# Vision tower: the patch weights move to another DMA queue and the position products move between the patch products

## The diff under test

The DMA of `wp` leaves the sync queue and is issued by the scalar engine between `pos_table` and `pos_w2`. The four `keep_warm` products that stood after the first position product now stand ahead of the wait for its table. The second position product goes behind the products of the second piece (ahead of the third), with its waits, and the first product into each part of a bank now has `start=True`.

```diff
         @block.sync
         def _(sp):
-            sp.dma_start(wp[:, :, :], I["wp"]).then_inc(dma["wp"], 16)
             for k in range(KB // 2):
                 sp.dma_start(patches[:, 2 * k:2 * k + 2, :], I["patches"][:, 2 * k:2 * k + 2, :]).then_inc(dma_x[k], 16)
...
             act.dma_start(pos_table[:, :], I["pos"]).then_inc(dma["pos"], 16)
+            act.dma_start(wp[:, :, :], I["wp"]).then_inc(dma["wp"], 16)
             act.dma_start(pos_w2, I["early"][0:D + 2, POS_W2_AT:POS_W2_AT + D]).then_inc(dma["pos_w2"], 16)
...
             pe.wait_ge(zeroed, 1)
             keep_warm(WARM["wait"])
+            keep_warm(WARM["patches"])
             pe.wait_ge(dma["pos"], 16)
             mm(bank[POS_BANK][0:D, 0:T], pos_w1, grid.rearrange("p (t b) -> p t b", b=B)[:, :, 0], start=True, stop=True).then_inc(pos_made, 1)
-            keep_warm(WARM["patches"])
-
-            pe.wait_ge(dma["pos_w2"], 16)
-            pe.wait_ge(zeroed, 2)
-            pe.wait_ge(pos_relu, 1)
-            for c, cols in enumerate(HALVES):
-                mm(bank[EMB_BANKS[c]][c * D:(c + 1) * D, HALVES[0]], pos_w2, pos_hid[:, cols], start=True, stop=False)
+
             pe.wait_ge(dma["wp"], 16)
             for k in range(0, KB, 2):
+                if k == 4:
+                    pe.wait_ge(dma["pos_w2"], 16)
+                    pe.wait_ge(zeroed, 2)
+                    pe.wait_ge(pos_relu, 1)
+                    for c, cols in enumerate(HALVES):
+                        mm(bank[EMB_BANKS[c]][c * D:(c + 1) * D, HALVES[0]], pos_w2, pos_hid[:, cols], start=False, stop=False)
                 pe.wait_ge(dma_x[k // 2], 16)
                 for c, cols in enumerate(HALVES):
                     for r in range(2):
                         last = mm(bank[EMB_BANKS[c]][r * D:(r + 1) * D, HALVES[0]], wp[:, k + r, :], patches[:, k + r, cols],
-                                  start=(k == 0 and r != c), stop=(k == KB - 2))
+                                  start=(k == 0), stop=(k == KB - 2))
```

## The computation

```python
patches = x.reshape(b, C, NP, P, NP, P)
patches = patches.transpose(0, 2, 4, 1, 3, 5).reshape(b, NP * NP, C * P * P)   # 512 tokens x 768
embedded = jnp.einsum('bnk,kd->bnd', patches, Wp) + bp                          # Wp: 768 x 64
pos = jax.nn.relu(xy @ W1 + b1) @ W2 + b2
return embedded + pos
```

## Where the time went without the edit

| what | value |
|---|---|
| median of 3 runs | 125.96 us (125.88 to 126.65) |
| the profiled execution: its own time, its span | 126.19 us, 124.4 us |
| TensorE busy | 115.5 us, 93% of the span |
| granted TensorE clock, mean | 0.998 of full |
| DMA share of the chain that ended last | 5%, all of it `wide<-in_patches` |
| DMA busy share and rate, 1.30 to 4.00 us | 0.77, 219 GB/s |
| the same, 4.00 to 6.00 us | 0.97, 347 GB/s |
| the same, 6.00 to 8.40 us | 1.06, 428 GB/s |

### Its profile

The page is one execution under the profiler, slowest core; times in us unless marked ns, Lnnn a source line. Parts: engine busy times, 40 slices in busy tenths (PEclk is TensorE's granted clock), DMA queues, the critical chain, the costliest instruction groups (busy, mean ns, idle before and its releaser), DMA issues.

```text
span 124.4 us, 2961 instructions
## 1 busy us (share of the span) xinstructions
PE 115.5 (93%) x980; PEld 58.5 (47%) x985; DVE 80.2 (64%) x192; ACT 61.8 (50%) x129; POOL 50.7 (41%) x100
## 2 busy tenths in 40 slices
PE   5998899898999999999999999999998989969992
PEld 2344799894452333333232332333233753848871
DVE  0007345546558459999987998698689788462242
ACT  4201723931696857477257527735666177241240
POOL 7807629996558656667866611101110000000000
PEclk9999999999999999999999999999999999999999
DMA  4999999999400126666756777535600000000001
GB/s 104 340 425 447 427 286 221 254 277 373 173 8 0 40 76 206 200 217 202 196 171 196 201 208 204 190 113 173 172 0 0 0 0 0 0 5 5 0 5 42
DMA packets 8546, 19.14 MB, mean 154 GB/s; under 512 B 2512, under 2 KB 2960, under 8 KB 8147
## 3 DMA queue, kind: packets, MB, share of 16 engines
q1 hardware_dynamic: 8368, 18.90, 48.1%
q10 hardware_dynamic: 163, 0.06, 0.2%
HBM read 18.69 MB, written 0.26 MB: 152 GB/s over the span
## 4 chain that ended last, share of the span: by engine, by line
PE 75%; DVE 13%; DMA 5%; issue 2%; SPq 1%; ACT 1%; DVEq 0%
PE banks L933 25%; PE banks L947 22%; PE banks L1066 6%; PE banks L841 6%; DMA wide<-in_patches 5%; DVE wide L735 3%; PE banks L987 2%; PE banks L886 2%; PE banks L903 2%; DVE stats L593 1%; DVE centred L598 1%; DVE mean_var L596 1%; DVE wide L698 1%; DVE wide L605 1%; PE banks L1046 1%
## 5 line engine op out<-in xcount | busy, mean ns | idle before, releaser
L519 ACT ACTIVATE hb<-banks,late 128x512 f32<-128x512 f32 x60 | 36.9, 687 | 22.6 <-PE banks L933 21.9
L933 PE MATMUL banks<-x_two,w_two 64*128 64x512 f32 x128 | 32.1, 616 | 0.3
L947 PE MATMUL banks<-hb,w2e 128*64 128x512 f32 x128 | 30.4, 603 | 0.0
L698 DVE SCALAR_TENSOR_TENSOR wide<-banks,b_t,room 128x512 f32<-128x512 f32 x31 | 23.1, 746 | 4.4 <-PE banks L947 4.4
L704 DVE TENSOR_TENSOR half<-half,wide 128x512 f32<-128x512 f32 x29 | 20.4, 703 | 1.0
L933 PEld LDWEIGHTS banks<-x_two,w_two 64*128 64x128 f32 x128 | 10.9, 185 | 19.5 <-issue 11.9
L947 PEld LDWEIGHTS banks<-hb,w2e 128*64 128x64 f32 x128 | 7.9, 136 | 20.8 <-ACT hb L519 10.8
L453 POOL COPY w_two<-w_experts 128x256 f32 x16 | 6.9, 436 | 22.4 <-PE banks L933 19.7
L453 POOL COPY w_own<-w_experts 128x256 f32 x27 | 12.0, 450 | 7.4 <-issue 6.5
L436 POOL TENSOR_TENSOR w_experts<-w_experts,ws_t 128x256 f32<-128x256 f32 x16 | 11.0, 730 | 2.4 <-DMA w_experts<-in_wr_t 2.4
L775 PE MATMUL banks<-zeros 128*128 128x512 bf16 x28 | 8.9, 435 | 1.6 <-POOL zeros L408 1.3
(11 more groups left out here) (177 smaller groups left out, 152.5 us busy)
## 6 DMA issues: line engine op xcount, KB each, us to landing
room<-gates_dram SPq DMA_DIRECT2D x64, 128.0 KB, 3.1
w_experts<-in_wr_t SPq DMA_DIRECT2D x1, 2048.0 KB, 14.3
w_two<-in_w SPq DMA_DIRECT2D x8, 256.0 KB, 10.2
w2e<-in_w2e SPq DMA_DIRECT2D x1, 2048.0 KB, 15.1
wide<-in_patches SPq DMA_DIRECT2D x3, 512.0 KB, 5.5
w_qkvg<-in_qkvg SPq DMA_DIRECT2D x1, 1024.0 KB, 8.4
late<-in_late SPq DMA_DIRECT2D x1, 620.5 KB, 9.3
wo_rows<-in_wo_diag SPq DMA_DIRECT2D x4, 64.0 KB, 14.0
```

What stands on the lines that cost most here:

```text
L519: A(hb[:, s % HELD, :], bank[Z_BANKS[s % QUAD]][:, :], ACT.Relu, bias=b1_t[:, expert_of(s):expert_of(s) + 1]).then_inc(h_relu, 1)
L698: V.scalar_tensor_tensor(prod[:, i % 2, :], bank[Y_BANKS[i % QUAD]][:, :], b2_t[:, i:i + 1], gates_sb[:, u, :], ALU.add, ALU.mult).then_in ...
L933: last = mm(bank[Z_BANKS[(2 * i + r) % QUAD]][:, :], w1_two[rows, i, :], x2_two[rows, :], start=True, stop=True)
L947: last = mm(bank[Y_BANKS[i % QUAD]][k * D:(k + 1) * D, :], w2e[:, k * E // 2 + i, :], hb[:, (2 * i + k) % HELD, :], start=True, stop=True)
```

## Timing with the edit

Change in run time: +2.8%.

The changed kernel is slower: 129.13, 129.80 and 130.09 us, against 125.88 to 126.65 us before. The ratio is 1.0276, 95% interval 1.0222 to 1.033, which is 3.5 us. (Some executions of either kernel are slower, the kernel before's at up to 131.5 us and one of the changed kernel's four at 137.13 us; the ratios here leave them out.) The profiled execution took 130.09 us, with a span of 127.7 us, 3.3 us longer than before, and a mean granted clock of 0.987.

The account below looks back on a forecast made before the run. The prediction took the embedding as the bound, set by the third patch piece with TensorE nearly as tight. Earlier pieces' gain was spent by weights at 5.8 us: 125.96 + 0.05, about 126.0 us, range 125.4 to 126.9 us.

Parts of the forecast that it names:

- the third patch piece sets the end and the rest hangs on the embedding: Start of the kernel: third piece lands at 8.41 us, embedding is done at 9.53 us, everything later follows that moment.
- the pieces land up to 0.45 us earlier: Patch DMAs on the sync queue: at best the third lands at 7.96 us, the first at 5.44 instead of 5.89 us.
- the weights land at 5.8 us: Weights on the scalar queue, issued at about 1.35 us: landing at 5.8 us spends the gain; break-even is 5.75 us.
- The prediction's adverse case: Scalar queue gets a small DMA share: weights at 7.2 us, embedding 1.45 us later, 127.4 us; slower by over 1%: 0.11.
- 28 records of TensorE need 0.135 us each: Embedding products: 24 patch and 4 position records make 3.78 us, all behind the weights and the first piece.
- the prediction's own sum: Embedding's end: 3.78 us of TensorE records after the weights or first piece; from 5.44 us it ends at 9.22 us.
- the second position table and the relu don't count: Embedding: the second position table has until the third piece, and the relu too, so neither adds time.

## Afterwards

### Why the prediction was wrong

The main cause of the outcome: the weights, moved to the scalar queue, landed 3.7 us later, which made the embedding 0.64 us late, and a later table of the sync queue, `late`, landed 0.65 us earlier. Together they put a long GpSimd multiplication 0.13 us ahead of a VectorE operation on the critical path (`xn`, the normalized tokens), which then took 1.29 instead of 0.30 us. During that stall TensorE idled 1.56 us, and its clock then fell to half, so that the projections took 7.13 instead of 5.46 us. With GpSimd's multiplication held back until the VectorE operation was done, the changed kernel went from 1.0276 to 1.0048 of the kernel before: 2.9 of its 3.5 us are this meeting and what follows from it. The reverse holds too: one GpSimd multiplication added to the kernel before, just ahead of `xn`, made `xn` take 1.32 us and the kernel 1.4 us slower. With the weights put back at the head of the sync queue, and the new order of the products kept, the kernel took 0.9992 of the time before.

**That the third patch piece sets the end and the rest hangs on the embedding.** The first half was right for the kernel before. The second, that the rest of the kernel hangs on the moment of the embedding, was the step that failed: the prediction moved everything behind the embedding by the same amount, and two terms of the measured time, 0.99 us of `xn` and 1.67 us of the projections, were not in its sum. GpSimd's work hung on two things, the embedding and the DMA of the late table, and with the first later and the second earlier its place against VectorE changed. The row to read was GpSimd's wait of 1.29 us for that table: it was the distance that kept two engines apart, on an engine nowhere near the critical path. Rows of `xn` and of that multiplication, 12.31 and 13.44 us, were in the trace and were not set against each other.

**That the pieces land up to 0.45 us earlier.** Right in sign, too small: the first landed at 4.6 instead of 5.9 us and the third at 7.7 instead of 8.4 us, with the weights no longer ahead of them. It was of no use, since the first product also needs the weights.

**That the weights land at 5.8 us.** They landed at 6.89 us, 5.54 us after their issue. The prediction's adverse case had 7.2 us, for a small share of the DMA engines. The trace shows first a wait and then a small share: no scalar-queue packet at all from 3 to 4 us, then 0.06 MB from 4 to 5 us and 0.13 MB from 5 to 6 us, of some 0.4 MB in each.

**That 28 records of TensorE need 0.135 us each, so that the end comes 3.78 us after the weights.** Too large: with all data there they took 2.84 us, 0.10 us each. The figure came from the time of eight records to the very end of the last, and the same reading put the end of the embedding before at 9.53 us, where the copy behind it began at 9.15 us. So the late weights cost 0.64 us, where the prediction's own sum would have given 1.1 us for a landing at 6.89 us. The weights later than estimated and the products quicker than estimated partly cancelled here, which is luck.

**That the second position table and the relu don't count.** Right: TensorE did not wait for either. With the old order and the weights on the scalar queue the kernel took 1.0414 of the time before: there TensorE stood idle 2.27 us until the second position table had landed behind the weights.

**The range.** Its upper end was 126.9 us. Without the meeting the changed kernel would have lain at about 126.6 us, 0.6 us above the forecast; the clock, the largest of the three terms, was not in the sum at all. What is shown of it: its mean was 0.987 or less in all four executions of the changed kernel. With the multiplication held back it was 0.996 or more in nine of ten. An added multiplication in the kernel before made the same 1.58 us gap, and the clock fell in one of four executions; with the same gap moved later (13.1 to 14.6 instead of 12.1 to 13.6 us) in three of four; with the earlier wait for the weights filled in the changed kernel, in one of four; with zero products in the gap itself, down to 0.26 us of idle time in the profiled execution, in one of four. The kernel before, with a gap of 0.57 us in its trace, had 0.987 in 7 of 33, so one of four is no sign of a cause. That the gap itself costs the clock is likely and not shown; whether it falls also depends on something these runs do not show.

### What to carry to other kernels

Before moving a DMA in a queue, list what every later transfer of that queue releases, and read the idle time of the side engines as distances: an operation held by a DMA for 1.3 us may be what keeps it out of another engine's way. Where a GpSimd operation on SBUF tensors can meet a VectorE operation with two SBUF inputs on the critical path, try ordering them by a semaphore; one wait on GpSimd, idle enough to bear it, took back 2.9 us here. A second DMA queue was no faster lane: the weights took 5.54 us on it and 2.4 us at the head of the queue that carries the bulk, so what the first product needs is better issued there, ahead of the bulk.

### What the runs showed of the hardware

- VectorE's multiplication of two SBUF tensors, 128 x 128 float32, takes 0.29 us alone and took 1.28 us when a GpSimd multiplication of SBUF tensors (1.26 us) had started 0.13 us before; it was done 0.15 to 0.17 us after that one's end. The small GpSimd operation that came next was stretched in turn, 0.38 or 0.35 us instead of 0.23 us. An addition with one input in PSUM ran beside the same GpSimd operation in 0.41 us. The Trainium skill, page "SBUF — State Buffer", section "Who interferes with whom", states this: a VectorE instruction with two SBUF inputs contends with a GpSimd instruction that reads SBUF, and whoever starts first blocks the other. The traces agree, 1.28 against 0.29 us; for the other order, VectorE first and GpSimd blocked, there is only the small operation, 0.38 against 0.23 us.
- Two queues on the same DMA engines did not share evenly in time: 0.40 MB of one and nothing of the other from 3 to 4 us, though the other's DMA of 192 KB had been issued at 1.35 us.
- Equal idle gaps of TensorE (1.56 to 1.58 us) were followed by half clock in some executions and not in others, in two profiled ones at the same place, 13.1 to 14.6 us; and a mean clock of 0.987 also came in 7 of 33 executions of the kernel before.
- The first zero products of every kernel here start 0.43 us apart and later ones 0.21 us, and one execution ran 16 patch records in 3.51 instead of 1.95 us, while the granted clock of those windows reads 1.00: the column does not show every loss of pace. What slowed those records is not shown.
